# Layer norm of a selective scan in time-major blocks, a fifth of its input products on GpSimd, and an earlier order in a Fourier layer

## The chip, the core and the metric

The program runs on one core of a Trainium2 chip. The metric is the device time of one execution in microseconds (us). The engines are TensorE (PE in the profile; PEld its weight loads), VectorE (DVE), ScalarE (ACT), GpSimd (POOL) and SyncE (SP), which issues the DMAs. Everything is float32 unless said otherwise.

## What is computed

Four residual layers on an image of shape (2, 64, 256, 256): each normalises its input by groups and adds its result to it. The change lies in the second and third.

```python
x = x + _L0_conv_ref(_gn(x), ...)          # attention over 3x3 neighbours
x = x + _L1_conv_ref(_gn(x), ...)          # two Mamba scans, a layer norm behind each
x = x + _L2_conv_ref(_gn(x), ...)          # 8x8 Fourier filter, depthwise 3x3, gated GELU
x = x + _L3_conv_ref(_gn(x), ..., 1)       # 8x8 cosine transform, rounded

def _mamba(x, ...):                        # inside the second layer
    u, res = split(x @ in_w.T)
    u = silu(causal_conv4(u) + conv_b)
    delta = softplus((u @ xproj[:r].T) @ dt_w.T + dt_b)
    B, C = u @ xproj[r:].T                 # 16 states each
    h = exp(delta * A) * h + delta * B * u # along time, for 128 channels x 16 states
    y = (h * C).sum(states) + u * D
    return (y * silu(res)) @ out_w.T
x = _layernorm(_mamba(x)); x = _layernorm(_mamba(x))
```

## The kernel before, in words

`channel_stats`, `score_maps` and `attention_layer` make the first layer, `mamba_layer` the second, `fft_layer` the third, `dct_layer` the fourth; they run one after the other.

**The scan (`mamba_layer`).** The 65536 pixels are cut into 64 chunks of T = 1024 time steps. A task is one scan layer (l) of one image (b) on one chunk, 256 tasks in all. A task has 16 steps n (called scan n here), in four quarters q of four; a partition of a step's tile is a pair of channel and state. For each step:

- ACT makes the decay exp(delta A) from `d_bc` (L1151), into the ring `da` or, for the steps of `POOL_X`, straight into the PSUM tiles `px`.
- DVE multiplies delta u (`du_bc`) with B, which PE has spread into `px` (`spread_b`, L991), one TENSOR_TENSOR (L1274); for steps 8 to 11, the `POOL_X`, POOL makes this product instead from `du_bc` and `b_bc` into `xs` (`front_x`, L1316).
- DVE scans (TENSOR_TENSOR_SCAN, L1280) into a ring of 8 tiles `h`.
- POOL multiplies the scanned step with C (`c_bc`), in place (L1324, m2 in this text).

Once a quarter's four products are there PE sums the states into `py` (`add_y`, L1005). The tiles `d_bc`, `du_bc`, `b_bc` and `c_bc` are filled by DMAs of 512 KB that SP issues in a fixed order (`spread_delta`, `spread_du`, `spread_b`, `spread_c`, L872 to L890).

Beside the steps of task t run the front of the task after it (convolution and both SiLU, `front_u` to `front_soft`) and the back of the task before it: `gate` on DVE (L1247), `back_z` (PE with `w_out`, ACT Square and Copy, L1107 and L1108), `back_var` (PE with `ones64`), Ln and Exp on the whole tile (L1112, L1116), `back_zn` (POOL multiplies z by 1/std, L1302) and `back_norm` (ACT, gain and bias). Every engine has one instruction stream, and the code of its `main` is its order: an instruction that waits holds all behind it. On PE the order around the change is `add_y(t, 1)`, `spread_b(t, 3)` (the B of steps 12 to 15), `back_var`, `add_y(t, 2)`; on POOL two tables say after which step an extra product stands:

```python
OUT_AT, DU_AT, ZN_AT = 0, 10, 13
POOL_X_AT = {0: 0, 2: 1, 3: 2, 5: 3}
DECAYS = (0, 1, 2, 3, 4, 5, 6, 7, 12, 13, 8, 14, 9, 10, 15, 11)
```

Every fourth task POOL also adds the residual of a finished chunk (`output`, L1307) and DVE takes its statistics. SP's order after m2 of step 7 is: c_bc for quarter 3, then for the next task three `d_bc`, `b_bc`, `du_bc` 0, the fourth `d_bc`, `c_bc` (it waits for m2 of step 11), `du_bc` 1 to 3.

**The Fourier layer (`fft_layer`).** 64 slots and two short ones at the end. A slot is eight image rows of half the channels of an image; in it DVE does six units of five taps of the depthwise convolution (L1826), PE the other taps (`conv_piece`, L1591), ACT and POOL the rest (L1720, L1926), and beside that PE, DVE and ACT bring the next slot through the filter: `widen` (PE, L1565), `filter_` (DVE, L1832), `from_freq` (PE, L1574), `place` (ACT, L1701). The tables `CONV_AT`, `WIDEN_AT`, `BACK_AT`, `TAP_AT` and others give the tick (0 to 29) of each.

Of the kernel before, what the change touches and what calls it, by code (L numbers as in the profile page):

```python
# [678 lines left out]
def mamba_layer(nc, dram, bn1, bn2, L, T):  # L679
# [7 lines left out]
    POOL_X = (8, 9, 10, 11)  # L687
    NX = len(POOL_X)
    NM = N - NX
    PAD = 8  # L690
    ctx = ExitStack()
    with ctx:
# [141 lines left out]
        def _(eng):  # L834
# [32 lines left out]
            def spread_b(t):  # L867
# [61 lines left out]
        def _(pe):  # L929
# [79 lines left out]
            def back_z(t, now, after):  # L1009
# [3 lines left out]
                else:  # L1013
                    pe.wait_ge(rs_done, t.nth(0, 2) - 2)
                halves(pm, w_out[t.l][:, :], yg).then_inc(z_ps, 1)

            def back_var(t):
                pe.wait_ge(zc_done, t.nth(1, 2))
                halves(pm, ones64, sq).then_inc(var_ps, 1)

            def main(t, before, after, done):
# [17 lines left out]
                if before:  # L1039
                    back_var(before)  # L1040
# [12 lines left out]
            back_var(LAST)  # L1053

        @block.scalar
        def _(act):
# [61 lines left out]
            def back_norm(t):
                act.wait_ge(zn_done, t.nth())
                later = t.k >= 1  # L1120
                b = t.b
                if t.l == 0:
# [4 lines left out]
                    for rows, at in ((slice(64, 128), 3), (slice(0, 64), 2)):  # L1127
                        nc.scalar.activation(hy[b][rows, at:at + T], zc[rows, :], ACT.Identity,
                                             bias=ln_b[0][rows, :], scale=ln_g[0][rows, :]).then_inc(hy_done, 1)
                else:  # L1130
# [28 lines left out]
            def main(t, before, after, done):  # L1159
# [1157 lines left out]
```

## Time and profile before

| | us |
|---|---|
| median of 3 runs | 19109.42 (19099.32 to 19221.73) |
| the profiled execution, its own time | 19099.55 |
| its span, first to last instruction | 19097.7 |
| busy in it: DVE / POOL / PE / ACT | 17998.3 / 17116.8 / 13183.2 / 11214.6 |

The profile is of one execution. Busy time is the time in which an engine worked on instructions; the bracket behind a row of the timeline is the idle time of that engine just before, and who ended it. Matmuls are recorded twice each (float32 goes through in two passes), so PE's counts are double those of the program.

### The profile page before, as it was taken

The numbers are of one execution on the slowest core, as the hardware profiler recorded it, in microseconds if no ns is written. First come the engines' busy times: TensorE is split into PE (matmuls) and PEld (weight loads), VectorE is DVE, ScalarE is ACT, GpSimd is POOL, SyncE is SP. The second block draws the span as 40 slices with busy tenths as digits, with TensorE's granted clock in tenths as the row PEclk, the third lists the DMA queues.
The fourth block names the chain that finished last, engine by engine and source line by source line (L and its number), as shares of the span: only waits on it lengthen the run. The fifth ranks groups of instructions, "written<-read, shape, count | busy, mean of one in ns | idle before, by whom it ended". The sixth has DMA issues, their size and how long they took to land. (4 is left out here: it accounts for less than half of the span.)

```text
span 19097.7 us, 148278 instructions
## 1 busy us (share of the span) xinstructions
PE 13183.2 (69%) x46046; PEld 4686.6 (25%) x46046; DVE 17998.3 (94%) x11644; ACT 11214.6 (59%) x12335; POOL 17116.8 (90%) x7353
## 2 busy tenths in 40 slices
PE   4876666666666666666666666666666669999985
PEld 2321111111111111111111111111111134444444
DVE  5989999999999999999999999999999979999996
ACT  1116666666666666666666666666666646666663
POOL 3989999999999999999999999999999969999991
PEclk8997777777777777777777777777777779999997
DMA  4335555555555555555555555555555511111114
GB/s 125 114 109 138 134 135 139 139 134 138 139 134 136 140 138 133 137 139 137 134 139 139 134 137 140 137 133 138 139 138 134 137 49 34 34 34 34 34 29 146
DMA packets 616199, 2249.26 MB, mean 118 GB/s; under 512 B 74881, under 2 KB 92147, under 8 KB 591091
## 3 DMA queue, kind: packets, MB, share of 16 engines
q1 hardware_dynamic: 610146, 2232.63, 45.1%
q10 hardware_dynamic: 5265, 7.14, 0.1%
q8 instruction: 371, 6.08, 0.1%
q14 instruction: 417, 3.42, 0.1%
HBM read 990.77 MB, written 174.96 MB: 61 GB/s over the span
## 5 line engine op out<-in xcount | busy, mean ns | idle before, releaser
L1324 POOL TENSOR_TENSOR h<-h,c_bc 128x1024 f32<-128x1024 f32 x4096 | 9603.5, 2357 | 789.4 <-DVE h L1280 742.6
L1280 DVE TENSOR_TENSOR_SCAN h<-da,state,px 128x1024 f32<-128x1024 f32 x3072 | 7209.3, 2347 | 109.6
L1151 ACT ACTIVATE da<-d_bc,a_neg 128x1024 f32<-128x1024 f32 x3072 | 3492.6, 1144 | 2643.9 <-DVE h L1280 2619.4
L1005 PE MATMUL py<-h,ysel 128*32 128x512 f32 x16384 | 2740.3, 801 | 2587.8 <-POOL h L1324 2587.3
L1274 DVE TENSOR_TENSOR px<-px,du_bc 128x1024 f32<-128x1024 f32 x3072 | 3782.8, 1231 | 312.0 <-PE px L991 86.9
L1926 POOL TENSOR_TENSOR acc<-acc,ta 128x1024 f32<-128x1024 f32 (+1 forms) x976 | 2273.0, 2339 | 230.3 <-DVE acc L1826 135.8
L1316 POOL TENSOR_TENSOR xs<-du_bc,b_bc 128x1024 f32<-128x1024 f32 x1024 | 2409.6, 2353 | 0.0
L1280 DVE TENSOR_TENSOR_SCAN h<-px,state,xs 128x1024 f32<-128x1024 f32 x1024 | 2316.8, 2326 | 0.0
L1826 DVE SCALAR_TENSOR_TENSOR p_c<-zb,w_dw,p_c 128x1024 f32<-128x1024 f32 (+1 forms) x1560 | 1983.2, 1271 | 135.7 <-PE p_c L1591 112.2
L991 PE MATMUL px<-cf,bsel 32*128 32x512 f32 x3072 | 1339.8, 959 | 916.5 <-DVE h L1280 916.5
L1151 ACT ACTIVATE px<-d_bc,a_neg 128x1024 f32<-128x1024 f32 x1024 | 1144.6, 1118 | 900.6 <-DVE h L1280 885.9
L1005 PEld LDWEIGHTS py<-h,ysel 128*32 128x32 f32 x16384 | 507.6, 130 | 4404.1 <-POOL h L1324 3183.0
L1591 PE MATMUL p_c<-zb,diag 128*128 128x512 f32 x2320 | 1179.8, 607 | 115.8 <-DVE acc L1826 91.7
L1720 ACT ACTIVATE ta<-zb,w_dw 128x1024 f32<-128x1024 f32 (+1 forms) x976 | 1074.1, 1127 | 142.4 <-POOL acc L1926 120.5
L962 PE MATMUL pm<-hx,w_tap 128*128 128x512 f32 x1024 | 760.7, 911 | 536.2 <-ACT hx L1072 536.2
L1574 PE MATMUL p_i<-basis,v 128*128 128x128 f32 x6144 | 953.9, 292 | 107.3 <-ACT zb L1701 98.7
L674 POOL TENSOR_TENSOR apr<-apr 128x1024 f32<-128x1024 f32 x390 | 912.2, 2357 | 97.3 <-DVE apr L653 73.2
L1701 ACT ACTIVATE zb<-p_i 128x384 f32<-128x384 f32 x1024 | 524.5, 512 | 766.2 <-PE p_i L1574 762.5
L1574 PEld LDWEIGHTS p_i<-basis,v 128*128 128x128 f32 x6144 | 770.8, 192 | 619.9 <-issue 523.2
L970 PE MATMUL pm<-hy,w_res 64*128 64x512 f32 x512 | 482.0, 1094 | 634.6 <-ACT u L1082 634.6
L991 PEld LDWEIGHTS px<-cf,bsel 32*128 32x128 f32 x3072 | 330.9, 256 | 2031.9 <-issue 1410.6
L1112 ACT ACTIVATE yg<-pm,eps_c 128x1024 f32<-128x1024 f32 x256 | 285.0, 1113 | 885.4 <-PE pm L933 885.4
(219 smaller groups left out, 19460.0 us busy)
## 6 DMA issues: line engine op xcount, KB each, us to landing
d_bc<-delta SPq DMA_DIRECT2D x1024, 512.0 KB, 8.5
du_bc<-du SPq DMA_DIRECT2D x1024, 512.0 KB, 8.5
c_bc<-c_rows_dram SPq DMA_DIRECT2D x1024, 512.0 KB, 5.3
b_bc<-c_rows_dram SPq DMA_DIRECT2D x256, 512.0 KB, 8.1
hx<-x_dram SPq DMA_DIRECT2D x252, 256.5 KB, 6.3
st_x<-in_x_dram SPq DMA_DIRECT2D x32, 1024.0 KB, 4.9
ax<-in_x_dram SPq DMA_DIRECT2D x64, 512.0 KB, 3.4
xr<-x_dram SPq DMA_DIRECT2D x64, 512.0 KB, 6.1
```

Of the source, the lines that this page charges most:

```text
L991: last = nc.tensor.matmul(px[(t.par + q // 3 + q) % 2][:, cut], bsel[rows, q, :], cf[rows, cut], start=True, stop=True)
L1005: last = nc.tensor.matmul(py[32 * j:32 * j + 32, cut], ysel[:, :], h[:, (4 * q + j) % 8, cut], start=False, stop=(q == Q - 1))
L1151: nc.scalar.activation(out[:, :], d_bc[:, n % J, :], ACT.Exp, scale=a_neg[t.l][:, n:n + 1]).then_inc(da_done, 1)
L1274: nc.vector.tensor_tensor(out=x[:, :], in0=b[:, :], in1=du_bc[:, j, :], op=ALU.mult).then_inc(m1_done, 1)
L1280: nc.vector.tensor_tensor_scan(h[:, n % 8, PAD:T + PAD], a[:, :], x[:, :], state[:, 2 * t.l + t.b, n:n + 1], ALU.mult, ALU.add).then_inc(s ...
L1316: nc.gpsimd.tensor_tensor(out=xs[i][:, :], in0=du_bc[:, n % J, :], in1=b_bc[:, :], op=ALU.mult).then_inc(xs_done, 1)
L1324: nc.gpsimd.tensor_tensor(out=h[:, n % 8, 0:T], in0=h[:, n % 8, PAD:T + PAD], in1=c_bc[q % 2][:, :], op=ALU.mult).then_inc(m2_done, 1)
L1574: last = nc.tensor.matmul(p_i[:, c], v[j // 2 % 2][:, j % 2, c], basis[:, 1, :], start=True, stop=True)
L1591: last = nc.tensor.matmul(p_c[odd(s, u)][:, i * 512:i * 512 + rows * W], diag[:, oc, t, :], zb[b][:, oc, y:y + rows, dx:dx + W], start=(t ...
L1720: nc.scalar.activation(ta[odd(s, u)][t][:, 0:n * W].rearrange("p (y x) -> p y x", y=n), zb[b][:, oc, y:y + n, dx:dx + W], ACT.Identity, sc ...
L1826: nc.vector.scalar_tensor_tensor(out=out, in0=zb[b][:, oc, y:y + n, dx:dx + W], scalar=w_dw[:, oc, m:m + 1], in1=other, op0=ALU.mult, op1= ...
L1926: nc.gpsimd.tensor_tensor(out=acc[h][oc][:, c], in0=acc[h][oc][:, c], in1=ta[o][t][:, c], op=ALU.add).then_inc(added, 1)
```

## The change

- Layer norm: z comes out of PE as [128 time steps, 64 features] in 8 blocks (`yg` is now the stationary operand). ACT squares each block with `accum_out` (8 instructions, row sums into `rs`), takes Ln and Exp of [128, 8], scales each block into `zt` (8 instructions); PE turns the blocks back with the identity (`back_turn`, 16 matmuls for l = 0, 8 for l = 1) into `pm`, and `back_norm` reads it there, one decay earlier than before. `back_var`, ACT's Copy of z and POOL's `back_zn` are gone.
- Step 7 joins `POOL_X`: its product is made by POOL, from a second tile `b_bc` that SP fills at the end of `spread_first`; its decay goes to PSUM, and ACT takes the decays in a new order.
- `front_silu` stands one decay earlier on ACT.
- Fourier layer: `widen`, `filter_` and `from_freq` one tick sooner, some taps and conv pieces moved, one semaphore for both halves of GELU in place of two.

```diff
-    POOL_X = (8, 9, 10, 11)
+    POOL_X = (8, 9, 10, 7, 11)
...
-        OUT_AT, DU_AT, ZN_AT = 0, 10, 13
-        POOL_X_AT = {0: 0, 2: 1, 3: 2, 5: 3}
+        OUT_AT, DU_AT = 0, 10
+        POOL_X_AT = {0: 0, 2: 1, 3: 2, 4: 3, 5: 4}
-        DECAYS = (0, 1, 2, 3, 4, 5, 6, 7, 12, 13, 8, 14, 9, 10, 15, 11)
+        DECAYS = (0, 1, 2, 3, 4, 5, 6, 12, 7, 13, 8, 14, 9, 15, 10, 11)
...
             def spread_first(t):
                 for j in range(J - 1):
                     spread_delta(t, j)
-                spread_b(t)
+                spread_b(t, 2)
                 spread_du(t, 0)
                 spread_delta(t, J - 1)
                 spread_c(t, 0)
                 for j in range(1, J):
                     spread_du(t, j)
+                spread_b(t, 1)
...
             def back_z(t, now, after):
...
-                halves(pm, w_out[t.l][:, :], yg).then_inc(z_ps, 1)
-            def back_var(t):
-                pe.wait_ge(zc_done, t.nth(1, 2))
-                halves(pm, ones64, sq).then_inc(var_ps, 1)
+                for k in range(KB):
+                    last = nc.tensor.matmul(pm[:, 64 * k:64 * k + 64], yg[:, 128 * k:128 * k + 128], w_out[t.l][:, 0:64],
+                                            start=True, stop=True)
+                last.then_inc(z_ps, 1)
+            def back_turn(t):
+                pe.wait_ge(zt_done, t.nth())
+                for p in ((0, 1) if t.l == 0 else (t.b,)):
+                    for k in range(KB):
+                        last = nc.tensor.matmul(pm[64 * p:64 * p + 64, 128 * k:128 * k + 128], zt[:, k, :], ident, start=True, stop=True)
+                last.then_inc(turned_ps, 1)
...
             def back_z(t):
                 act.wait_ge(z_ps, t.nth())
-                nc.scalar.activation(sq[:, :], pm[:, :], ACT.Square).then_inc(zc_done, 1)
-                nc.scalar.activation(zc[:, :], pm[:, :], ACT.Copy).then_inc(zc_done, 1)
+                for k in range(KB):
+                    last = nc.scalar.activation(sq[:, k, :], pm[:, 64 * k:64 * k + 64], ACT.Square, accum_out=rs[:, 0, k:k + 1])
+                last.then_inc(var_done, 1)
...
+            def back_scale(t):
+                act.wait_ge(rs_done, t.nth(1, 2))
...
+                for k in range(KB):
+                    last = nc.scalar.activation(zt[:, k, :], pm[:, 64 * k:64 * k + 64], ACT.Copy, scale=rs[:, 1, k:k + 1])
+                last.then_inc(zt_done, 1)
...
                 if n in POOL_X:
                     out = px[(t.par + n) % 2]
-                    act.wait_ge(scanned, t.nth(n - 2, N))
+                    if n == 7:
+                        act.wait_ge(m1_done, t.nth(TILED.index(6), NM))
+                    else:
+                        act.wait_ge(scanned, t.nth(n - 2, N))
...
-            def back_zn(t):
-                pool.wait_ge(rs_done, t.nth(1, 2))
-                nc.gpsimd.tensor_tensor(out=zc[:, :], in0=zc[:, :], in1=rs[:, :], op=ALU.mult).then_inc(zn_done, 1)
...
-        CONV_AT = {0: (1, 0), 1: (1, 1), 5: (2, 0), 6: (2, 1), 7: (2, 2), 8: (2, 3), 10: (3, 0), 11: (3, 1),
+        CONV_AT = {1: (1, 0), 2: (1, 1), 5: (2, 0), 6: (2, 1), 7: (2, 2), 8: (2, 3), 10: (3, 0), 12: (3, 1),
-        WIDEN_AT = {3 * p + 1: p for p in range(NP)}
-        BACK_AT = {3 * (j // 2) + 4 + j % 2: j for j in range(NJ)}
+        WIDEN_AT = {3 * p: p for p in range(NP)}
+        BACK_AT = {3 * (j // 2) + 3 + j % 2: j for j in range(NJ)}
...
-        FILTER_N = {3 * p + 3: p for p in range(NP)}
+        FILTER_N = {3 * p + 2: p for p in range(NP)}
```

POOL's order in one task of the scan. `h<-h,c_bc` is the product with C (m2), `xs` the product delta u B for a step of `POOL_X`. From m2 of step 0 to m2 of step 7, before:

```order
L1324 TENSOR_TENSOR h<-h,c_bc0 128x1024
L1316 TENSOR_TENSOR xs0<-du_bc,b_bc 128x1024
L1324 TENSOR_TENSOR h<-h,c_bc0 128x1024 x2
L1316 TENSOR_TENSOR xs1<-du_bc,b_bc 128x1024
L1324 TENSOR_TENSOR h<-h,c_bc0 128x1024
L1316 TENSOR_TENSOR xs2<-du_bc,b_bc 128x1024
L1324 TENSOR_TENSOR h<-h,c_bc1 128x1024 x2
L1316 TENSOR_TENSOR xs3<-du_bc,b_bc 128x1024
L1324 TENSOR_TENSOR h<-h,c_bc1 128x1024 x2
```

The same stretch on POOL now, also from m2 of step 0 to m2 of step 7:

```order
L1346 TENSOR_TENSOR h<-h,c_bc0 128x1024
L1338 TENSOR_TENSOR xs0<-du_bc,b_bc2 128x1024
L1346 TENSOR_TENSOR h<-h,c_bc0 128x1024 x2
L1338 TENSOR_TENSOR xs1<-du_bc,b_bc2 128x1024
L1346 TENSOR_TENSOR h<-h,c_bc0 128x1024
L1338 TENSOR_TENSOR xs2<-du_bc,b_bc2 128x1024
L1346 TENSOR_TENSOR h<-h,c_bc1 128x1024
L1338 TENSOR_TENSOR xs3<-du_bc,b_bc1 128x1024
L1346 TENSOR_TENSOR h<-h,c_bc1 128x1024
L1338 TENSOR_TENSOR xs4<-du_bc,b_bc2 128x1024
L1346 TENSOR_TENSOR h<-h,c_bc1 128x1024 x2
```

One more `xs` (step 7, `xs3`) stands ahead of m2 of steps 5, 6 and 7; the `zc` product, which stood behind m2 of step 13, is gone.

ACT in the second half of a task, from its last decays (steps 9, 10, 15, 11 before; 15, 10, 11 now) to the first decay of the next task. `px` and `da` are decays, `state` a copy of the last column. Before:

```order
L1151 ACTIVATE px<-d_bc,a_neg 128x1024 x2
L1151 ACTIVATE da<-d_bc,a_neg 128x1024
L1151 ACTIVATE px<-d_bc,a_neg 128x1024
L1107 ACTIVATE yg<-pm 128x1024
L1108 ACTIVATE zc<-pm 128x1024
L1157 ACTIVATE state<-h 128x4
L1112 ACTIVATE yg<-pm,eps_c 128x1024
L1116 ACTIVATE yg<-yg 128x1024
L1151 ACTIVATE da<-d_bc,a_neg 128x1024
```

And now:

```order
L1177 ACTIVATE da<-d_bc,a_neg 128x1024
L1177 ACTIVATE px<-d_bc,a_neg 128x1024 x2
L1123 ACTIVATE sq,rs<-pm 128x64 x8
L1183 ACTIVATE state<-h 128x4
L1128 ACTIVATE rs<-rs,eps_c 128x8
L1130 ACTIVATE rs<-rs 128x8
L1137 ACTIVATE zt<-pm,rs 128x64 x8
L1177 ACTIVATE da<-d_bc,a_neg 128x1024
```

Eighteen small instructions stand where four wide ones stood, and the copy of the states of steps 4 to 7 is still behind the squares.

PE at the start of a slot of the Fourier layer. `p_c` is a conv piece, `p_fr` a `widen`, `p_i` a `from_freq`, `p_qo<-ge` the projection. Before:

```order
L1591 MATMUL p_c<-zb,diag 128x512 x3
L1565 MATMUL p_fr<-w_in,ft 128x384 x2
L1591 MATMUL p_c<-zb,diag 128x512
L1565 MATMUL p_fr<-w_in,ft 128x384 x2
L1574 MATMUL p_i<-basis,v 128x128 x3
L1606 MATMUL p_qo<-ge,w_out 64x512 x2
```

And now:

```order
L1609 MATMUL p_c<-zb,diag 128x512 x2
L1583 MATMUL p_fr<-w_in,ft 128x384 x2
L1609 MATMUL p_c<-zb,diag 128x512 x2
L1583 MATMUL p_fr<-w_in,ft 128x384 x2
L1592 MATMUL p_i<-basis,v 128x128 x3
L1624 MATMUL p_qo<-ge,w_out 64x512 x2
```

The first two pieces are unit 0 of the new slot; the first `widen` now stands ahead of unit 1's pieces, where it stood between them.

## Rows read from the trace of the kernel before

**Rows 1.** Windows: the scan, then the Fourier layer (length, busy of each engine, clock).

```profile
core 0: us, PE busy (x) PEld busy (x) DVE busy (x) ACT busy (x) POOL busy (x), PEclk, DMA share, GB/s
1361.00:15495.00 14134.00, 9180.98 (x27728) 2620.58 (x27728) 13653.87 (x7603) 8813.61 (x9357) 13242.48 (x5696) 0.72 0.54 136
15495.00:18700.00 3205.00, 2843.60 (x14038) 1452.86 (x14036) 2992.85 (x2727) 2074.16 (x2604) 2875.78 (x1232) 0.98 0.12 31
```

**Rows 2.** Timeline of DVE (start us, length us), four tasks of the scan.

```profile
10006.54 2.35 DVE L1280 TENSOR_TENSOR_SCAN h<-da,state,px 128x1024 f32<-128x1024 f32 x1
...
10035.54 9.05 DVE L1280 TENSOR_TENSOR_SCAN h<-px,state,xs 128x1024 f32<-128x1024 f32 x4
10044.70 1.23 DVE L1274 TENSOR_TENSOR px<-px,du_bc 128x1024 f32<-128x1024 f32 x1
...
10048.35 1.23 DVE L1274 TENSOR_TENSOR px<-px,du_bc 128x1024 f32<-128x1024 f32 x1
...
10060.66 2.35 DVE L1280 TENSOR_TENSOR_SCAN h<-da,state,px 128x1024 f32<-128x1024 f32 x1
...
10075.79 1.23 DVE L1274 TENSOR_TENSOR px<-px,du_bc 128x1024 f32<-128x1024 f32 x1 [0.71 <-PE px L991]
...
10225.29 2.35 DVE L1280 TENSOR_TENSOR_SCAN h<-da,state,px 128x1024 f32<-128x1024 f32 x1
```

**Rows 3.** Timeline of POOL, the same first task; the last row is every fourth task's.

```profile
10008.97 2.35 POOL L1324 TENSOR_TENSOR h<-h,c_bc 128x1024 f32<-128x1024 f32 x1 [1.39 <-DVE h L1280]
...
10016.40 2.35 POOL L1324 TENSOR_TENSOR h<-h,c_bc 128x1024 f32<-128x1024 f32 x1 [0.45 <-DVE h L1280]
...
10035.71 9.28 POOL L1324 TENSOR_TENSOR h<-h,c_bc 128x1024 f32<-128x1024 f32 x4 [0.29 <-DVE h L1280]
10044.94 2.35 POOL L1298 TENSOR_TENSOR du<-delta,u 128x1024 f32<-128x1024 f32 x1
...
10122.44 2.38 POOL L1307 TENSOR_TENSOR xo<-xo,xr 128x1024 f32<-128x1024 f32 x1
```

**Rows 4.** Groups by line: count, busy us, mean ns, idle us before and its releaser.

```profile
L1274 DVE TENSOR_TENSOR px<-px,du_bc 128x1024 f32<-128x1024 f32 x3072 | 3782.8, 1231 | 312.0 <-PE px L991 86.9
L1316 POOL TENSOR_TENSOR xs<-du_bc,b_bc 128x1024 f32<-128x1024 f32 x1024 | 2409.6, 2353 | 0.0
L1302 POOL TENSOR_TENSOR zc<-zc,yg 128x1024 f32<-128x1024 f32 x256 | 601.9, 2351 | 15.9 <-ACT yg L1116 15.9
```

**Rows 5.** Timeline of PE: sums over states (L1005) and B of the last quarter (L991).

```profile
10038.10 3.64 PE L1005 MATMUL py<-h,ysel 128*32 128x512 f32 x16 [6.64 <-POOL h L1324]
10042.41 1.13 PE L991 MATMUL px<-cf,bsel 32*128 32x512 f32 x4 [0.66 <-DVE h L1280]
...
10063.64 1.93 PE L1005 MATMUL py<-h,ysel 128*32 128x512 f32 x16
```

**Rows 6.** Timeline of SP's queue; then one DMA's landing, then all 1024 of `du_bc`.

```profile
10049.81 3.91 SPq L877 DMA_DIRECT2D c_bc<-c_rows_dram  x1
10053.81 5.91 SPq L890 DMA_DIRECT2D du_bc<-du  x3
...
du_bc<-du SPq DMA_DIRECT2D x1, 512.0 KB, 8.1
...
DMA to landing us min/median/max: 6.1/8.5/13.1
```

**Rows 7.** ACT: a Square in the timeline, then groups of a medium and a small ACTIVATE.

```profile
10041.20 1.00 ACT L1107 ACTIVATE yg<-pm 128x1024 f32<-128x1024 f32 x1
...
L1701 ACT ACTIVATE zb<-p_i 128x384 f32<-128x384 f32 x1024 | 524.5, 512 | 766.2 <-PE p_i L1574 762.5
...
L1157 ACT ACTIVATE state<-h 128x4 f32<-128x4 f32 x1023 | 200.1, 196 | 0.0
```

**Rows 8.** Fourier layer: DVE's taps in total; PE at the start of a slot.

```profile
L1826 DVE SCALAR_TENSOR_TENSOR p_c<-zb,w_dw,p_c 128x1024 f32<-128x1024 f32 (+1 forms) x1560 | 1983.2, 1271 | 135.7 <-PE p_c L1591 112.2
...
17055.09 0.92 PE L1565 MATMUL p_fr<-w_in,ft 64*128 64x384 f32 x4 [1.68 <-DVE v L1832]
```

More of the change, by code:

```diff
@@ L730, in mamba_layer @@
         h = sb("h", [128, 8, T + PAD])
-        b_bc = sb("b_bc", [128, T])
+        b_bc = {q: sb(f"b_bc{q}", [128, T]) for q in (1, 2)}
         xs = [sb(f"xs{i}", [128, T]) for i in range(NX)]
         yg = sb("yg", [128, T])
-        sq = rs = yg
-        zc = sb("zc", [128, T])
+        zt = sb("zt", [128, KB, 64])
+        sq = sb("sq", [128, KB, 64])
+        rs = sb("rs", [128, 2, KB])
         xr = sb("xr", [128, T])
@@ L955, in front_u @@
                 if now and now.from_(2):
-                    pe.wait_ge(rs_done, now.nth(0, 2) - 4)
+                    pm_read(TASKS[now.c - 2])
                 elif now:
@@ L1039, in main @@
                 if before:
-                    back_var(before)
+                    back_turn(before)
                 add_y(t, 2)
@@ L1127, in back_norm @@
                     for rows, at in ((slice(64, 128), 3), (slice(0, 64), 2)):
-                        nc.scalar.activation(hy[b][rows, at:at + T], zc[rows, :], ACT.Identity,
+                        nc.scalar.activation(hy[b][rows, at:at + T], pm[rows, :], ACT.Identity,
                                              bias=ln_b[0][rows, :], scale=ln_g[0][rows, :]).then_inc(hy_done, 1)
@@ L1134, in back_norm @@
                         act.wait_ge(bn_done, t.k)
-                    nc.scalar.activation(xo[rows, :], zc[rows, :], ACT.Identity,
+                    nc.scalar.activation(xo[rows, :], pm[rows, :], ACT.Identity,
                                          bias=ln_b[1][rows, :], scale=ln_g[1][rows, :]).then_inc(lno_done, 1)
@@ L1176, in main @@
                     front_soft(after)
+                decay(t, 7)
                 decay(t, 13)
@@ L1180, in main @@
                 decay(t, 9)
+                decay(t, 15)
                 decay(t, 10)
-                decay(t, 15)
                 decay(t, 11)
@@ L1187, in main @@
                 if before:
-                    back_ln(before)
                     back_rstd(before)
+                    back_scale(before)
                 for n in range(3):
@@ L1194, in main @@
                         keep_state(t, 2)
-                if before:
-                    back_norm(before)
+                        if before:
+                            back_norm(before)
             norm_hx(FIRST)
@@ L1256, in main @@
                 near, far = px[t.par], px[1 - t.par]
-                dbu = {**{n: (near, far) for n in range(3)}, 3: (near, near), **{n: (far, near) for n in range(4, 7)}, 7: (far, far),
+                dbu = {**{n: (near, far) for n in range(3)}, 3: (near, near), **{n: (far, near) for n in range(4, 7)},
                        **{n: (near, far) for n in range(12, 15)}, 15: (near, near)}
@@ L1315, in front_x @@
                     pool.wait_ge(scanned, t.nth(n, N) - N)
-                nc.gpsimd.tensor_tensor(out=xs[i][:, :], in0=du_bc[:, n % J, :], in1=b_bc[:, :], op=ALU.mult).then_inc(xs_done, 1)
+                nc.gpsimd.tensor_tensor(out=xs[i][:, :], in0=du_bc[:, n % J, :], in1=b_bc[n // J][:, :], op=ALU.mult).then_inc(xs_done, 1)
             def main(t, before, after, done):
@@ L1331, in main @@
                         front_du(after)
-                    if before and n == ZN_AT:
-                        back_zn(before)
             front_du(FIRST)
             whole_run(main)
-            back_zn(LAST)
             output(NK - 1)
```

69 lines of the change are left out of this document (38 added, 31 removed).

## The prediction

> **What bounds the kernel now.** I read the windows first: the scan fills 14134 us of the span and the Fourier layer 3205, and in both DVE has the least idle time (13653.87 of 14134 busy, 2992.85 of 3205), POOL the next (13242.48) [rows 1]. So a term counts only where it moves DVE, or where POOL or a transfer comes to stand ahead of DVE. Then I read the timelines of the scan beside each other. I measure from S, the end of scan 0 of a task: S = 10006.54 + 2.35 = 10008.89 [rows 2]. The next S is 10063.01, after 54.12 us; four tasks take 10225.29 - 10006.54 = 218.75 [rows 2], and 64 such groups make 14000 us, the scan. In two tasks of four DVE sits 0.7 us for PE's second B tile, L991 [rows 2]; over the run such waits are 86.9 us [rows 4].
>
> The reader should see three rates in those rows. DVE needs 3.65 us for a step with its own product (10044.70 to 10048.35) and 9.05/4 = 2.26 for one whose product POOL made [rows 2]. POOL needs 2.31 an instruction back to back ((9.28 - 2.35)/3) and waits for DVE a little at steps 0, 2 and 7 [rows 3]: it has slack, some 3 us a task. PE, after 6.64 us of nothing, takes 3.64 for a quarter's sum over states, where the same sum takes 1.93 when the array was at work before [rows 5]; the granted clock was 0.72 on the mean in the scan, part of it at the half level (1.2 GHz) and part at the full one (2.4 GHz), and 0.98 in the Fourier layer [rows 1].
>
> **Scan, DVE's own work.** Step 7 loses its product: 3.65 - 2.26 = 1.39 us a task. The 0.7 us wait in half of the tasks should go too: there ACT is late with the SiLU, PE with the gate behind it and L991 behind that; with SiLU one decay sooner L991 waits for scan 2 alone. (If the wait stayed it would cost nothing more: it lies inside the one found below, as POOL's queue gets to step 4 at S + 16.8, later than scan 4.) Without any new wait a task would last 54.12 - 1.39 = 52.73.
>
> **Scan, POOL.** It gives up `zc` (2351 ns) and takes one more `xs` (2353 ns) [rows 4]: its sum stays. But the new product stands before m2 of step 7, and the old one stood behind step 13. From m2 of step 2, at S + 7.51 [rows 3], ten instructions now follow without a gap (m2 of 2 to 7, four `xs`), so m2 of step 7 ends at 7.51 + 9 x 2.31 + 2.35 = S + 30.65, against 10035.71 + 2.35 = S + 29.17 before [rows 3]. Scan 7 itself starts at S + 23.1 (scan 8 stood at 10035.54, S + 26.65, less 3.65 and the gap), and its product is ready at 7.51 + 5 x 2.31 + 2.35 = S + 21.4: no wait there.
>
> **Scan, where it is given back.** On PE `spread_b(t, 3)`, the B of steps 12 to 15, still stands behind the sum of quarter 1, which waits for m2 of step 7. Before, the sum ended at S + 32.85 and the B tile waited 0.66 for DVE [rows 5]; DVE took it at S + 35.81 (10044.70). Now: 30.65 + 0.05 + 3.64 + 1.13 + 0.05 = S + 35.5, while DVE comes for it at 35.81 - 1.39 = S + 34.42. A new wait of 1.1 us on DVE, ended by PE's L991. From that product to the next S it is 10063.01 - 10044.70 = 18.31 [rows 2], so a task lasts 35.5 + 18.31 = 53.85. In every fourth task `output` (2.38 in POOL's queue [rows 3]) pushes m2 of step 2 to S + 9.32 and everything behind by 1.81: 55.66; DVE's statistics in that task lie inside that.
>
> **Scan, transfers.** `du_bc` 1 of the next task is issued behind `c_bc`, which waits for m2 of step 11. Before, m2 of step 11 ended at 10049.60 (`du` at 10044.94, then one m2 [rows 3]), c_bc was issued from 10049.81 for 3.91, `du_bc` 1 at 10053.81, landing 8.1 later: 12.3 us after m2, at S + 53.0 [rows 6], and DVE wanted it at S + 54.2. Now m2 of step 11 ends at 30.65 + 5 x 2.31 = S + 42.2, so the tile lands at S + 54.5, and DVE wants it at 53.85 + 0.1: 0.55 late. The lower bound is 0, as the queue is a little emptier ahead of it (the `d_bc` DMAs no longer wait for ACT's decays of steps 9 and 10, which are done before m2 of step 7 now); the upper is that of the largest landing, 13.1, five us more [rows 6]. I take 0.3, between 0 and the row. The second `b_bc` goes behind all `du_bc` and is wanted 27 us later: nothing.
>
> Four tasks: 3 x (53.85 + 0.3) + 55.66 = 218.1, against 218.75: -0.65, and 64 of them -42 us.
>
> **Scan, the layer norm.** ACT's four wide instructions become 18 small ones. The trace has no ACTIVATE of 64 columns and none with an accumulator; the bounds are 196 ns (4 columns) and 512 (384 columns) [rows 7], so 16 of them cost 3.1 to 8.2 us, and I take 0.25 each by the nearer row, 4 us, in place of 4.2. ACT has them in time: the squares begin 1.1 us behind scan 9 as now (10041.20 [rows 7]), at S + 31, and end by 33; the copy of the states of steps 4 to 7 stands behind them, and scan 12 needs it at S + 36.8. `zt` is ready by 36. The turn on PE is 16 matmuls of 128 columns in two passes for l = 0, half for l = 1; at the half level four passes of 512 columns in turn took 3.64 [rows 5], so one of 128 takes 0.23 and the turn at most 7.3: it ends by S + 43.3. The sum of quarter 2 behind it waits for m2 of step 11 at 42.2 anyway, and the next scan 0, which needs that sum, starts at S + 51.5: 0. The Trainium skill (ScalarE: Activation LUTs, What ACT_TABLE_LOAD costs) speaks against such pieces: it gives each ACTIVATE a fixed 186 ns, 93 more for each pointer operand, and 0.833 ns a column. By that price 16 pieces come to about 4 us, and the sum stays as it is; the trace agrees for 384 columns (506 by the rule, 512 in rows 7).
>
> **Fourier layer.** DVE waits 112.2 us there for PE's conv pieces (76 times) [rows 8]. PE itself loses time at the start of a slot: it sits 1.68 us for DVE's first `filter_` [rows 8]. With the filter one tap (1.3 us) sooner and a `widen` (0.92) ahead of unit 1's pieces PE gains up to 2 us a slot and its last pieces come sooner. The gain can't pass 112; the loss, if one more group of that size (0.92) ahead of unit 3's pieces makes DVE late in each of 64 slots, is 59. I take -42, a little over a third of the waits, since their length varies and not all are of one unit.
>
> **Sum.** 19099.55 - 42 - 42 = 19015 us, against the profiled execution's own time; the median of the runs shown is 10 us over that.
>
> **The rivals.**
> Faster: the new wait does not form. If PE is at its full level when m2 of step 7 comes, the sum takes 1.93 [rows 5], the B tile is there at S + 33.8 and DVE never stops; `du_bc` then sets the loop. With 11.3 in place of 12.3 (a c_bc issue that is not held up) that is about 53.5 a task and 54.9 with output, 215.4 in four: -214 us, and with -80 in the Fourier layer 18805. Against it: PE is idle between the projection and m2 of step 7 for as long as before or longer, and that made the sum 3.64 in the row.
> Transfers: if `du_bc` lands at the median, 8.5, and the issue takes what it took, the wait is 0.95, four tasks take 220.06, +84 us, and the kernel 19141; with 10 it would be near 19470. For it: DMA is busier by one tile of 512 KB in 13.
> Slower, the accumulator: if a Square with `accum_out` costs p us, the copy of the states ends at S + 31 + 8p + 0.2 and scan 12 (it starts at S + 36.8) waits for it once p is over 0.7; from there each 0.1 adds 0.8 us a task, 205 us. At p = 0.8 it is 19220. For it: no row has such an instruction; against it: 512 ns for a tile six times as wide.
> No gain in the Fourier layer: 19057.
>
> **How the numbers follow.** The forecast has 0.50, the faster rival 0.23, transfers 0.12, the accumulator 0.08, no gain in the Fourier layer 0.07. Over 1% (about what a measurement of this kernel tells from no change) means under 18918 or over 19300 from the median's side. Faster than that: most of the faster rival and a tail of the forecast, 0.25. Slower than that: the accumulator and the far end of the transfers, 0.11. The rest, 0.64, is within 1%. The range leaves out the accumulator and the ends of both others: from 18800, the faster rival, to 19150, late transfers.
>
> **What the next profile would show.** Right: L1274's calls down to 2816; on DVE a wait of about 1.1 us for PE's L991 at step 12 in most tasks, none at step 4; POOL without gaps from m2 of step 2 to step 15; four tasks in about 218.1. Wrong: no wait at step 12 (faster rival), waits for `du_bc` in most tasks, or DVE idle at scan 12 with ACT busy on L1123. In the Fourier layer the waits for p_c fall to about 70 us.

## The result and the profile after

The changed kernel takes 19083.27 us (median of 20 runs; the kernel before 19107.78, also 20 runs): a ratio of 0.9985, 95% interval 0.9978 to 0.9992, some 25 us less. One of the 20 executions of the changed kernel took 33427.16 us at a mean granted clock of 0.359, where the others had 0.79, and the ratio leaves it out. The forecast was 19015, so 84 less than the profiled execution of before; the time is inside the range and within 1% of before, as the likeliest case had it, but the gain is less than a third of the one that was summed up, and one of the two stages that were to gain lost instead. The profiled execution spans 19071.8.

The two stages went opposite ways. From the first scan 0 to the last gate the scan took 14012.7 us before (1413.86 to 15426.56) and takes 14053.9 after (1411.39 to 15465.29): 41 longer, where the sum had it 42 shorter. From the first to the last tap the Fourier layer took 3154.5 (15545.61 to 18700.13) and takes 3089.1 (15584.45 to 18673.56): 65 shorter, where the sum had 42. The windows of the two stages in the changed kernel, as in [rows 1]:

```profile
core 0: us, PE busy (x) PEld busy (x) DVE busy (x) ACT busy (x) POOL busy (x), PEclk, DMA share, GB/s
1361.00:15495.00 14134.00, 8877.83 (x35852) 3277.20 (x35852) 13301.62 (x7323) 8711.97 (x14980) 13215.11 (x5696) 0.74 0.57 146
15495.00:18700.00 3205.00, 2812.24 (x14136) 1471.45 (x14137) 3032.43 (x2760) 2089.70 (x2621) 2878.86 (x1236) 0.97 0.12 33
```

DVE is busy 352 us less in the scan's window (13653.87 in [rows 1]) and the scan is longer all the same; POOL's work is what it was. The waits of DVE from 8000 to 15000 us, some 128 tasks, say where its time went:

```profile
engine line waited for: us in total, times, longest us
DVE px L1300 <- PE px L1000: 191.1, 124, 2.8
DVE px L1300 <- DMA du_bc<-du: 57.9, 79, 2.6
```

L1300 is the product (L1274 before), L1000 the B tile (L991), L1306 the scan (L1280); DVE's other waits there are 2.5 us. Before, the same stretch held 45.0 us for the B tile, 64 times, and 1.4 for `du_bc`. Per task (7000 / 54.88 = 127.6 of them): the tile 1.50 in place of 0.35, `du_bc` 0.45 in place of 0.01, the product -1.39. That is +0.2 a task; by the ends of scan 0 of the first and the last task a task lasts 54.88 (1413.74 to 15407.48, over 255) against 54.72 (1416.21 to 15368.95).

One task shows the chain that the forecast described. DVE (scan 0, scans 7 to 11, the product of step 12) and POOL:

```profile
10036.20 2.35 DVE L1306 TENSOR_TENSOR_SCAN h<-da,state,px 128x1024 f32<-128x1024 f32 x1
...
10061.56 11.29 DVE L1306 TENSOR_TENSOR_SCAN h<-px,state,xs 128x1024 f32<-128x1024 f32 x5
10074.58 1.23 DVE L1300 TENSOR_TENSOR px<-px,du_bc 128x1024 f32<-128x1024 f32 x1 [1.73 <-PE px L1000]
```

```profile
10064.61 11.58 POOL L1346 TENSOR_TENSOR h<-h,c_bc 128x1024 f32<-128x1024 f32 x5
10076.14 2.36 POOL L1324 TENSOR_TENSOR du<-delta,u 128x1024 f32<-128x1024 f32 x1
10078.44 9.49 POOL L1346 TENSOR_TENSOR h<-h,c_bc 128x1024 f32<-128x1024 f32 x4
```

Here S is 10036.20 + 2.35 = 10038.55. The five m2 from 10064.61 are steps 6 to 10, so m2 of step 7 ends at 10064.61 + 2.31 + 2.36 = 10069.28, S + 30.73 (forecast 30.65). DVE comes for the product of step 12 at 10061.56 + 11.29 = S + 34.3 (forecast 34.42) and gets it at S + 36.03 (forecast 35.5). The half microsecond is on PE, in the timeline and in its windows:

```profile
10069.31 3.64 PE L1014 MATMUL py<-h,ysel 128*32 128x512 f32 x16 [10.76 <-POOL h L1346]
10072.88 1.65 PE L1000 MATMUL px<-cf,bsel 32*128 32x512 f32 x4
```

```profile
core 0: us, PE busy (x), PEclk, DMA share, GB/s
10058.00:10069.00 11.00, 0.55 (x5) 0.61 0.00 0
10069.00:10073.00 4.00, 3.69 (x18) 0.50 0.66 177
10073.00:10074.50 1.50, 1.50 (x5) 0.67 0.91 164
10074.50:10078.00 3.50, 3.29 (x34) 1.00 0.96 183
```

The sum of quarter 1 took the 3.64 us that was taken for it; the tile took 1.65, not the 1.13 of [rows 5]. There it had waited 0.66 for DVE behind the sum and ran at a granted clock of 1.00; now it follows the sum at once, with 0.67 granted on the mean, part of it still at the half level.

The pause in that row does not assure the full level. In the kernel before, the same tile took 1.13 us at a granted 1.00 in 71 of 128 tasks (8000 to 15000 us) and 2.08 at 0.50 in the other 57. One of these, behind the same pause:

```profile
8670.61 3.64 PE L1005 MATMUL py<-h,ysel 128*32 128x512 f32 x16 [6.56 <-POOL h L1324]
8674.92 2.08 PE L991 MATMUL px<-cf,bsel 32*128 32x512 f32 x4 [0.67 <-DVE h L1280]
```

There it cost nothing, as DVE came for it just behind its end. In the changed kernel, where DVE waits for it, the tile takes 1.44 on the mean of the same stretch, and 1.50 in the tasks without `output`.

SP's queue in that task, as in [rows 6]; `du_bc` 1 is the first of the three:

```profile
10078.58 1.44 SPq L891 DMA_DIRECT2D du_bc<-du  x1
10080.10 0.55 SPq L885 DMA_DIRECT2D d_bc<-delta  x1
10080.83 3.84 SPq L878 DMA_DIRECT2D c_bc<-c_rows_dram  x1
10084.77 6.21 SPq L891 DMA_DIRECT2D du_bc<-du  x3
```

`c_bc` leaves when m2 of step 11 has ended, at 10078.44 + 2.35 = S + 42.2 as forecast. Over the run `du_bc` 1 lands 0.1 us ahead of DVE on the mean (1.7 ahead in the kernel before) but late in 104 of 244 tasks, so the spread of its landing decides: sorted by groups of four tasks, 35 of 63 last less than 219 us (218.1 to 218.9) and 13 over 221.

ACT's small pieces:

```profile
L1137 ACT ACTIVATE zt<-pm,rs 128x64 f32<-128x64 f32 x1016 | 221.6, 329 | 4.3
L1123 ACT ACTIVATE sq<-pm 128x64 f32<-128x64 f32 x1016 | 207.5, 233 | 0.0
L1123 ACT ACTIVATION_READ_ACCUMULATOR sq<-pm 128x1 f32 x1016 | 205.3, 220 | 0.0
```

None of them shows up among DVE's waits. In the Fourier layer (L1847 is the tap, L1609 the conv piece) what [rows 8] had as 112.2 us, 76 times, is now:

```profile
DVE p_c L1847 <- PE p_c L1609: 26.2, 34, 5.2
```

### The profile page after: what moved, and what is told of

It is laid out like the page before. It is cut to its first block and busy times, and to the rows that moved or that the text cites. A ratio compares the mean times of both kernels' runs of the same rounds, so it can differ in the third digit from the quotient of the medians.

```text
span 19071.8 us, 171060 instructions
## 1 busy us (share of the span) xinstructions
PE 12838.6 (67%) x54238; PEld 5353.4 (28%) x54238; DVE 17677.8 (93%) x11388; ACT 11122.7 (58%) x17967; POOL 17089.5 (90%) x7353
## 5 line engine op out<-in xcount | busy, mean ns | idle before, releaser
L1306 DVE TENSOR_TENSOR_SCAN h<-da,state,px 128x1024 f32<-128x1024 f32 x2816 | 6609.4, 2347 | 100.6
L1177 ACT ACTIVATE da<-d_bc,a_neg 128x1024 f32<-128x1024 f32 x2816 | 3192.2, 1142 | 3132.5 <-DVE h L1306 2808.4
L1300 DVE TENSOR_TENSOR px<-px,du_bc 128x1024 f32<-128x1024 f32 x2816 | 3469.1, 1232 | 694.9 <-PE px L1000 393.0
L1338 POOL TENSOR_TENSOR xs<-du_bc,b_bc 128x1024 f32<-128x1024 f32 x1280 | 3014.1, 2355 | 0.0
L1306 DVE TENSOR_TENSOR_SCAN h<-px,state,xs 128x1024 f32<-128x1024 f32 x1280 | 2891.3, 2326 | 0.0
L1847 DVE SCALAR_TENSOR_TENSOR p_c<-zb,w_dw,p_c 128x1024 f32<-128x1024 f32 (+1 forms) x1560 | 1985.3, 1273 | 52.0 <-PE p_c L1609 26.2
L1177 ACT ACTIVATE px<-d_bc,a_neg 128x1024 f32<-128x1024 f32 x1280 | 1431.2, 1118 | 768.5 <-DVE h L1306 415.4
L1000 PE MATMUL px<-cf,bsel 32*128 32x512 f32 x3072 | 1209.5, 871 | 565.0 <-DVE h L1306 564.9
L1609 PE MATMUL p_c<-zb,diag 128*128 128x512 f32 x2320 | 1167.7, 604 | 85.9 <-DVE acc L1847 61.8
L1103 ACT ACTIVATE sr<-pm 128x512 f32<-128x512 f32 x512 | 279.4, 595 | 1088.3 <-DVE yg L1273 1077.8
L935 PE MATMUL pm<-u,w_bc 128*64 128x512 f32 x1024 | 731.4, 854 | 90.2 <-ACT sr L1103 89.9
L1000 PEld LDWEIGHTS px<-cf,bsel 32*128 32x128 f32 x3072 | 322.3, 250 | 1634.0 <-issue 820.5
```

Of the source, the lines that this page charges most:

```text
L1000: last = nc.tensor.matmul(px[(t.par + q // 3 + q) % 2][:, cut], bsel[rows, q, :], cf[rows, cut], start=True, stop=True)
L1177: nc.scalar.activation(out[:, :], d_bc[:, n % J, :], ACT.Exp, scale=a_neg[t.l][:, n:n + 1]).then_inc(da_done, 1)
L1300: nc.vector.tensor_tensor(out=x[:, :], in0=b[:, :], in1=du_bc[:, j, :], op=ALU.mult).then_inc(m1_done, 1)
L1306: nc.vector.tensor_tensor_scan(h[:, n % 8, PAD:T + PAD], a[:, :], x[:, :], state[:, 2 * t.l + t.b, n:n + 1], ALU.mult, ALU.add).then_inc(s ...
L1338: nc.gpsimd.tensor_tensor(out=xs[i][:, :], in0=du_bc[:, n % J, :], in1=b_bc[n // J][:, :], op=ALU.mult).then_inc(xs_done, 1)
L1609: last = nc.tensor.matmul(p_c[odd(s, u)][:, i * 512:i * 512 + rows * W], diag[:, oc, t, :], zb[b][:, oc, y:y + rows, dx:dx + W], start=(t ...
```

## The experiments

There are twelve; each ratio is against the kernel before, run on the same chip.

**The scan's part alone.** The Fourier layer's tables are those of before:

```diff
-        WIDEN_AT = {3 * p: p for p in range(NP)}
-        FILTER_N = {3 * p + 2: p for p in range(NP)}
+        WIDEN_AT = {3 * p + 1: p for p in range(NP)}
+        FILTER_N = {3 * p + 3: p for p in range(NP)}
...
```

> The changed kernel with the Fourier layer's slot tables of the kernel before: the scan's part of the change alone. Theory (the loss is in the scan: a 1.4 us wait for PE's B tile at step 12 and 0.4 us for du_bc, against 1.33 of product and 0.3 of SiLU wait saved, +0.16 us a task): about +41 us against the kernel before, 19150, ratio 1.002. Rival (the forecast's sum, a gain of 42 us in the scan, and the Fourier part gained little): 19065, ratio 0.998.

19152.81, 1.0026 (1.0015 to 1.0036), +46 us: the theory's loss, and the forecast's gain of 42 is outside the interval.

**The Fourier part alone.** The kernel before with the changed `fft_layer`.

> The kernel before with the changed Fourier layer alone. Theory: the 86 us that DVE no longer waits for p_c come back as about 65 us of span, 19043, ratio 0.9966, and the waits for p_c are about 26 us. Rival (the forecast's size): -42 us, 19065, ratio 0.998.

19046.22, 0.9968 (0.9956 to 0.9981), -61 us. The interval (36 to 84) holds the forecast's 42 too; the waits for p_c in its trace, 29.4 us in 34 times, are the theory's. The two parts add up to -15, with the whole change at -25.

**Step 11's product behind step 7.**

```diff
-        POOL_X_AT = {0: 0, 2: 1, 3: 2, 4: 3, 5: 4}
+        POOL_X_AT = {0: 0, 2: 1, 3: 2, 4: 3, 7: 4}
```

> The changed kernel with Pool's product of step 11 put behind m2 of step 7 (it stood behind step 5). Theory: m2 of step 7 ends 2.3 us sooner, at about S + 28.9, the sum of quarter 1 at S + 32.6, and the 1.4 us wait at step 12 is gone; m2 of step 11 still ends at S + 42.8, c_bc and du_bc 1 behind it land as before, and DVE, 1.4 sooner, now waits about 1 us for du_bc at step 1 in most tasks: a task of some 54.2, -170 us against the changed kernel, about 18910, ratio 0.990. Rival 1 (the wait at step 12 was not Pool's queue but PE's clock or the tile's own time): the wait stays, 19080. Rival 2 (du_bc follows sooner too): the whole 1.4 us comes back, -360, 18720, ratio 0.980.

18867.06, 0.9876 (0.9861 to 0.9891): 216 us under the changed kernel, between the theory's 170 and the 360 of rival 2. DVE's waits, 8000 to 15000 us:

```profile
DVE px L1300 <- DMA du_bc<-du: 149.1, 165, 2.4
```

No wait for the B tile is left, and the one for `du_bc` is 1.15 a task (149.1 / 130 tasks) in place of 0.45: half of what step 12 gave came back as a transfer that was late already.

**`du_bc` 1 ahead of `c_bc` on SP.**

```diff
+                spread_du(t, 1)
                 spread_c(t, 0)
-                for j in range(1, J):
+                for j in range(2, J):
```

> The changed kernel with du_bc 1 issued ahead of c_bc on SP's queue. Theory: du_bc 1 no longer stands behind c_bc's wait for m2 of step 11 and lands some 4 us sooner; the waits for du_bc at steps 1 and 2 (0.4 us a task on the mean) go, the wait at step 12 stays at 1.4: -90 us against the changed kernel, about 18990, ratio 0.994, and the groups of four tasks no longer fall into 218.5 and 222. Rival (the tile is late because the queues are full, not because of its place): the same 0.4 us a task waits on, or moves to Pool for c_bc, 19080 or above.

19041.31, 0.9966 (0.9954 to 0.9979): -42 against the changed kernel, half of what was expected. DVE's waits, and POOL's:

```profile
DVE px L1301 <- PE px L1001: 219.3, 128, 3.6
DVE px L1301 <- DMA du_bc<-du: 4.2, 8, 0.9
```

```profile
POOL h L1347 <- DMA c_bc<-c_rows_dram: 85.1, 42, 3.3
```

The tile's waits went from 57.9 to 4.2 as the theory said; 28 us of that came back at step 12 (219.3 for 191.1: in the tasks without `output` DVE is there 0.43 us sooner and the tile only 0.26), and POOL now waits 85.1 for `c_bc` (5.6 before the edit). So the rival holds too, in part.

**Both edits, and `du` behind step 9.** The second kernel adds

```diff
-        OUT_AT, DU_AT = 0, 10
+        OUT_AT, DU_AT = 0, 9
```

> The changed kernel with both edits: the product of step 11 behind m2 of step 7, and du_bc 1 ahead of c_bc on SP. Theory (two waits in line: the one at step 12 hides behind nothing, and the one for du_bc shows in full once it is gone): with step 12's wait gone DVE waited 1.16 us a task for du_bc; that goes too, less some 0.3 us that Pool waits for a later c_bc: a task of 53.2 on the mean, -200 us against step 11 moved alone, about 18670, ratio 0.977. Rival (c_bc, now 2 us later, stalls Pool's m2 of step 0 and all behind it, 0.66 us a task as in the run with du_bc 1 sooner): no gain over step 11 moved alone, 18870.

18667.36, 0.977 (0.9756 to 0.9783): the theory's 18670. One of its terms was off all the same: POOL waits 1.4 us a task for `c_bc` (182.3 us, 8000 to 15000), not 0.3, while DVE's waits of every kind are 0.3 a task.

> Both edits, and Pool makes du behind step 9 in place of step 10. Theory: du is done 2.3 us sooner, so du_bc 0 and 1 are issued while SP would have waited for m2 of step 11 anyway, and c_bc is not late: no waits for du_bc on DVE and none for c_bc on Pool, a task of 53.1, about 18640, ratio 0.9755, 30 us under both edits alone. Rival (c_bc was never what Pool waited on in that version): the same time as both edits, within 15 us.

18623.22, 0.9746 (0.9733 to 0.976), the fastest version, 2.4% under the changed kernel: 44 us under both edits where the theory had 30 and the rival at most 15. What is left of DVE's waits, first with both edits, then with `du` at step 9 (8000 to 15000 us each):

```profile
DVE px L1301 <- DMA du_bc<-du: 25.8, 32, 2.3
DVE px L1301 <- PE px L1001: 12.8, 24, 1.1
```

```profile
DVE px L1301 <- PE px L1001: 5.7, 12, 0.9
DVE px L1301 <- DMA du_bc<-du: 2.5, 2, 2.2
```

POOL still waits 28.0 us for `c_bc` in the last one (182.3 with both edits alone), not none. Two scans 0 in a row there:

```profile
10009.72 2.35 DVE L1307 TENSOR_TENSOR_SCAN h<-da,state,px 128x1024 f32<-128x1024 f32 x1
...
10062.44 2.35 DVE L1307 TENSOR_TENSOR_SCAN h<-da,state,px 128x1024 f32<-128x1024 f32 x1
```

52.72 is also the median of its tasks without `output`: what the forecast gave for a task "without any new wait" (52.73).

**Layer norm, SiLU order and Fourier part, step 7 back on DVE.**

```diff
-    POOL_X = (8, 9, 10, 7, 11)
+    POOL_X = (8, 9, 10, 11)
...
-        POOL_X_AT = {0: 0, 2: 1, 3: 2, 4: 3, 5: 4}
+        POOL_X_AT = {0: 0, 2: 1, 3: 2, 5: 3}
...
```

> The changed kernel with step 7's product back on DVE: layer norm, SiLU order and Fourier part as changed, Pool with four products and without the layer norm's. Theory (all of the scan's loss comes with the fifth product): DVE works 1.33 us a task more and waits neither at step 12 nor for du_bc; the 0.6 us wait at step 4 in half of the tasks is gone: four tasks 217.6, the scan -74, the Fourier layer -61: 18972, ratio 0.993. Rival (the layer norm in small pieces costs: PE's 24 more matmuls a task or ACT's 18 pieces with their 8 accumulator reads show up as waits): 19046 or more, no better than the Fourier part alone.

18969.75, 0.9927 (0.9915 to 0.994); the theory had 18972. All of DVE's waits from 8000 to 15000 us:

```profile
DVE px L1295 <- DMA du_bc<-du: 8.8, 15, 1.4
DVE px L1295 <- DVE h L1301: 1.4, 3, 0.5
```

Without the fifth product the change gains 140 us; with it, 25. The SiLU order and the layer norm's pieces together cost no wait, and the wait at step 4 is gone as forecast; which of the two took it away was not told apart.

**PE's B tile ahead of the sum.**

```diff
+                spread_b(t, 3)
                 add_y(t, 1)
-                spread_b(t, 3)
```

> The changed kernel with PE's B tile of steps 12 to 15 ahead of the sum of quarter 1 (it stood behind it). Theory (the queue of PE is late as a whole): the tile then waits for scan 10 at about S + 32.6 and is there at S + 34.0, so DVE's product of step 12 waits no more; but the sum of quarter 1, 3.64 us behind it, ends at S + 37.6, and scan 12 waits for that sum: the wait moves from the product to the scan of step 12 and the time stays, 19080, within 40. Rival (what the forecast's sum has for a wait that only the tile ends): 1.4 us a task less one for du_bc of 1, some -100 to -200 us, 18930.

19189.24, 1.0041 (1.0027 to 1.0055). The wait moved to scan 12 as the theory said, but it grew, so the time is 106 over the changed kernel, beyond the 40 allowed:

```profile
DVE h L1306 <- PE py L1014: 280.4, 127, 2.7
```

```profile
10067.70 2.08 PE L1000 MATMUL px<-cf,bsel 32*128 32x512 f32 x4 [10.65 <-DVE h L1306]
10069.70 3.64 PE L1014 MATMUL py<-h,ysel 128*32 128x512 f32 x16
```

The tile, now the first after the gap, takes 2.08 where 1.4 was taken, and the sum behind it still 3.64.

**PE kept at work ahead of the sum.** The z product of the task before is made six times over:

```diff
-                for k in range(KB):
+                for k in 6 * list(range(KB)):
                     last = nc.tensor.matmul(pm[:, 64 * k:64 * k + 64], ...
```

> The changed kernel with PE's eight z matmuls issued six times over in place of once (same data into the same place, so that PE works on from S + 20 to about S + 30, where it idled until m2 of step 7). Theory (the size of the new wait is PE's half level: the sum of quarter 1 takes 3.64 us and the B tile behind it 1.4 to 1.65 since PE was idle for 10.8 us ahead of them): PE is at its full level, the sum takes 1.93 and the tile 1.13, the tile is there at S + 34.4 when DVE comes at S + 34.8, the wait at step 12 goes, and du_bc at step 1 is late in most tasks instead, by about 1 us, as it was with step 11 moved alone: 18870 to 18900, ratio 0.988 to 0.989, granted clock about 1.0 in the sum. Rival (the sum's 3.64 us comes from what it reads, not from the clock): nothing changes, 19085, or it is later for the longer queue.

19021.0, 0.9955 (0.9942 to 0.9969): -62 against the changed kernel, not -190. PE, its windows, and DVE's waits:

```profile
10057.63 10.93 PE L1025 MATMUL pm<-w_out,yg 128*128 128x64 f32 x96
10069.71 1.93 PE L1014 MATMUL py<-h,ysel 128*32 128x512 f32 x16 [1.15 <-POOL h L1346]
10071.57 1.13 PE L1000 MATMUL px<-cf,bsel 32*128 32x512 f32 x4
```

```profile
10069.70:10071.60 1.90, 1.89 (x18) 1.00 0.38 65
10071.60:10072.70 1.10, 1.10 (x8) 1.00 0.85 294
```

```profile
DVE px L1300 <- DMA du_bc<-du: 151.9, 143, 3.2
DVE px L1300 <- PE px L1000: 62.2, 44, 2.8
```

In this task the durations are the theory's to the digit: at a granted 1.00 (2.4 GHz) 1.93 and 1.13, in place of 3.64 and 1.65. The Trainium skill (TensorE: Matmul & The Clock Gate, What's actually happening) calls the throttled clock the default that activity releases; this run agrees (1.00 in the sum behind the repeated matmuls, 0.50 behind the idle stretch of the changed kernel).

The time is not the theory's, because PE does not reach every sum at its full level. From 8000 to 15000 us the sum takes 1.92 to 1.94 in 83 of 128 tasks, and DVE waits at step 12 in none of them; in the other 45 it takes 2.46 to 3.64, and DVE waits in 44. In those 45 PE had been idle 2.1 us on the mean just ahead of the sum, in the 83 1.0; 23 of the 45 are fourth tasks, in which `output` pushes m2 of step 7 back. One of these, PE and DVE:

```profile
10124.21 3.31 PE L1014 MATMUL py<-h,ysel 128*32 128x512 f32 x16 [3.03 <-POOL h L1346]
10127.45 1.13 PE L1000 MATMUL px<-cf,bsel 32*128 32x512 f32 x4
10128.62 1.23 DVE L1300 TENSOR_TENSOR px<-px,du_bc 128x1024 f32<-128x1024 f32 x1 [0.85 <-PE px L1000]
```

`du_bc` is late by 1.2 us a task (151.9 / 128), near the theory's 1, and about as late in the 83 tasks as in the 45. What is left at step 12, 62.2 us or 0.49 a task, is 124 us in 256 tasks: without it the run would be near 18897, inside the theory's 18870 to 18900 (an estimate from these waits).

**Fourier: the filter at its old tap; PE's other parts at their old places; ACT's taps at their old places.** Three kernels, each an edit of the second experiment's kernel (the kernel before with the changed Fourier layer):

```diff
-        FILTER_N = {3 * p + 2: p for p in range(NP)}
+        FILTER_N = {3 * p + 3: p for p in range(NP)}
```

> The kernel before with the changed Fourier layer, but DVE's filters at their old taps (one later). Theory (in the trace before, 88.6 of the 105.7 us in which DVE waited for conv pieces stood at tap 25, the first of unit 5, in 62 slots, 1.4 us each; PE is late there as it lost time for v ahead of it, and the sooner filter is what gives it back): PE again sits for v, now at parts one place sooner, and the waits at tap 25 are back at 90 us or more: ratio 0.999 to 1.002. Rival (the order on PE alone brought the gain): the waits at tap 25 stay near 17 us and the ratio near 0.997.

19205.9, 1.0054 (1.0042 to 1.0067). Slower than before by 98 us, beyond the theory's 1.002, and not at its place: of the profile's waits for p_c, sorted by the number of the tap in its slot (0 to 29), tap 25 has 16.3 us, tap 20 has 104.3 and tap 10 has 50.1. (By this measure the 88.6 of 105.7 us of the expectation is 91.7 of 112.2.)

```diff
-        NEXT_AT = 26
-        PROJECT_AT = (3, 9)
-        WIDEN_AT = {3 * p: p for p in range(NP)}
-        BACK_AT = {3 * (j // 2) + 3 + j % 2: j for j in range(NJ)}
+        NEXT_AT = 27
+        PROJECT_AT = (4, 9)
+        WIDEN_AT = {3 * p + 1: p for p in range(NP)}
+        BACK_AT = {3 * (j // 2) + 4 + j % 2: j for j in range(NJ)}
```

> The kernel before with the changed Fourier layer, but PE's widen, from_freq, project and the next part at their old places (one later), the filters sooner. Theory (the sooner filter brings it): v is there when PE comes, the waits at tap 25 are mostly gone, some 20 to 40 us of 88.6, ratio 0.9975. Rival (both are needed: what PE does ahead of unit 5's pieces must itself come one sooner): the waits at tap 25 stay at 80 us or more, ratio 0.9995 to 1.001.

19253.22, 1.0073 (1.0059 to 1.0087): neither the theory nor the rival. Tap 25 has 30.9 us, but DVE now stands in its own filter (L1834, waiting for PE's p_fr; with the whole Fourier part that wait is 59.5 us, 8 times):

```profile
DVE v L1834 <- PE p_fr L1564: 222.3, 168, 21.1
DVE p_c L1828 <- PE p_c L1590: 62.0, 63, 8.4
```

The filter and PE's widen are one move; either half alone costs 100 to 150 us.

```diff
-        TAP_AT = {2: (0, 0), 3: (0, 1), 5: (0, 2), 6: (1, 0), 8: (1, 1), 9: (1, 2), 10: (2, 0), ...
-        CARRY_AT, GELU_BACK_AT, GELU_AT = 1, (11, 12), (22, 23)
+        TAP_AT = {2: (0, 0), 3: (0, 1), 4: (0, 2), 5: (1, 0), 6: (1, 1), 7: (1, 2), 9: (2, 0), ...
+        CARRY_AT, GELU_BACK_AT, GELU_AT = 1, (11, 12), (23, 24)
```

> The kernel before with the changed Fourier layer, but ACT's taps and gelus at their old places. Theory (ACT and Pool are off the path there): Pool's waits for ge are back at 139 us from 37, DVE's waits for p_c stay at 26, ratio 0.997 as with the whole Fourier part. Rival (part of the gain came from the ACT order): ratio 0.998 or above, with DVE waiting for what Pool or ACT makes.

19043.69, 0.9966 (0.9954 to 0.9979): as with the whole part, so ACT's order is worth nothing that shows. (POOL's waits for ge were expected back at 139 us and are 64.3.)

## Why the prediction was wrong

- **DVE's own work.** Right: 52.72 is what an ordinary task (one without `output`) takes once the waits are gone. Each product saved is worth 1.39.
- **POOL, and the place of the new wait.** Right: m2 of step 7 at S + 30.73 (30.65), a wait for the B tile at step 12 in 124 of some 128 tasks, none at step 4.
- **The size of that wait: the term that failed first.** "30.65 + 0.05 + 3.64 + 1.13 + 0.05" puts a tile at the full level behind a sum at the half level. The 1.13 was read from one row, and in 57 of 128 tasks of that same trace the tile took 2.08. It takes 1.65 in the task shown and 1.50 on the mean of ordinary tasks, and the wait there is 1.54 on the mean where 1.1 was taken. That the level makes the difference is shown by the run with PE kept at work: in the 83 of 128 tasks in which the sum takes 1.93 the wait is gone, and in 44 of the other 45 it is there.
- **`du_bc`, the second term.** The place was right and m2 of step 11 at S + 42.2 as well; 0.3 a task was taken, and 0.54 came on the mean of ordinary tasks (0.45 of all). On the mean the tile is there just in time (0.1 us ahead); DVE pays for the late ones, and the early ones give nothing back. A late tile does not feed the wait at step 12, as it holds back DVE and POOL's row alike: in the 85 ordinary tasks without such lateness step 12 waits 1.78 us, in the 43 with over 1 us of it 1.29.
- **The balance.** In an ordinary task the gain on DVE (1.39, and 0.35 on the mean for the wait at step 4) stood against 1.1 + 0.3. With 1.54 + 0.54 the sign turns: such a task lasts 54.65 where 54.15 was taken, half a microsecond 192 times, and the scan loses 41 to 46 us where 42 were to be gained. That the whole still came out somewhat faster is owed to the Fourier layer, which gained more than its term: two errors of opposite sign.
- **Output.** 55.66 was taken for the fourth task, 55.57 came (the mean by the ends of scan 0); no error there.
- **Layer norm.** "0" was right, and the pieces are as cheap as taken: eight copies fill 1.75 us, 0.22 each, and the eight squares 1.7. By the Trainium skill (ScalarE: Activation LUTs, What ACT_TABLE_LOAD costs) an estimate for 64 columns is 239 ns without a pointer operand and 332 with one; the trace agrees (233 and 329), and as neighbours overlap the row is shorter than its sum. (Sixteen of them, half with a pointer, come to 4.6 us by that estimate, not to the prediction's "about 4 us".)
- **Fourier layer.** The direction was right, the size low: -42 for -65 in the stage and -61 alone. "A little over a third of the waits" was chosen because not all are of one unit. Sorted by tap, 91.7 of the 112.2 us in the trace of before stand at tap 25, the first of unit 5, in 62 slots, 1.5 us each, and the change brought it to 18.2; the trace of before showed that already. The way there is not the forecast's: "PE gains up to 2 us a slot" by sitting less for the filter, but PE's waits for DVE's filter grew from 100.8 us (60 times) to 142.6 (126 times). That the filter and `widen` must move together is shown by the two runs above; what in the new order brings unit 5's pieces in time stays open.
- **The rivals.** Faster had its condition (PE at its full level) met in 83 of 128 tasks of the run with PE kept at work, and there the wait at step 12 did not form. The condition does not suffice for its time: `du_bc` has to come sooner too. For transfers the busier DMA was named; `du_bc` 1 takes 7.96 us from issue to landing on the mean in either kernel. The accumulator did not matter.
- **Two sums.** 35.5 + 18.31 is 53.81, not 53.85, which would have made the forecast's gain in the scan some 10 us larger. The transfers rival with a landing of 10 comes to 19430, not 19470.

What is open: why the landing of `du_bc` 1 falls into two groups of tasks was not tried. That a place on the queue is the cure is shown (57.9 to 4.2 us of waits).

## What to carry to other kernels

When work moves to an engine with slack, the sum of its queue is not the test: what counts is when each later instruction of that queue ends and who waits for it. Here the fifth product cost 115 us where it was put (25 gained with it, 140 without). Once a neighbour stood behind the m2 that others wait for, and a DMA and `du` each stood a place sooner, the kernel with it (18623.22) was 486 us under the kernel before, some 350 more than without that product. A wait removed alone uncovered the next one, at about half its price. And a duration is to be taken from all the rows of its kind, or from those in which the array came to the work at the same granted clock, not from one row.

## What the hardware showed

- A Square with `accum_out` is two instructions on ACT, 233 and 220 ns; they overlap, so that eight pairs fill only 10069.46 to 10071.18, 1.7 us.
- 40 more small matmuls a task (80 in the trace's count), of no use to the result, made the kernel 62 us faster (0.9955 for 0.9985): in 83 of 128 tasks the sum behind them took 1.93 us at a granted 1.00, where it took 3.2 to 3.64 in every task of the changed kernel, at 0.52 on the mean.
- The same four matmul records of the B tile took 1.13 us in 71 tasks of the kernel before and 2.08 in 57, at a granted 1.00 and 0.50.
